# Two-layer graph network on one core: counts' stores issued by ScalarE, transposed loads in two parts, other transfers moved to the last slots of a tile

## What was changed

The constant that divides a tile's transposed load goes from 4 to 2. Each of the two parts has two transposes, one per f16 part of A, and SyncE now issues one in each of slots 1 to 4, where it issued two before; each covers 10 blocks of 128 columns where it covered 5. The counts' store moves from SyncE to ScalarE, which issues it behind its own evictions. The store of finished rows moves from slot 2 to slot 5, the load of the next rows of x from slot 5 to slot 7, and the two transposes of second-layer weights from slot 6 to slots 6 and 7. TensorE waits for a part once in four slots where it waited once in two.

```diff
@@ -31,7 +31,7 @@
     PRE = 2
     PQ = PRE * QPT
     UA, UB, QB = 2, 1, 64
-    PARTS = 4
+    PARTS = 2
     BT = 4
     CS = P + 3 * SB
     SS = 8 * CS
@@ -457,24 +457,22 @@
             def store_quad(n, s):
 
                 sp.wait_ge(win_lo, n + 1)
-                sp.dma_start(c_dram[bass.ds(n, 1)].rearrange("a w p n -> p (a w) n"), c_stage(s)).then_inc(st_out[s], 16)
                 for q in range(2):
                     sp.dma_start(a_dram[q, bass.ds(n, 1)].rearrange("a w p n -> p (a w) n"),
                                  a_stage(s)[:, q]).then_inc(st_out[s], 16)
 
             a_rows = [a_dram[q].rearrange("g w (r k) n -> (g w r) (k n)", r=R) for q in range(2)]
 
-            def load_weights(td, e, j, summed=0):
-
-                if j == 0:
+            def load_weights(td, e, j, q, summed=0):
+
+                if j == q == 0:
                     for s in range(2):
                         sp.wait_ge(st_out[s], 3 * 16 * (QPT // 2) * (td + 1))
 
                     need(sp, agg_ready, summed)
                 k0, k1 = j * T // PARTS, (j + 1) * T // PARTS
-                for q in range(2):
-                    sp.dma_start_transpose(wts(e)[:, q, k0:k1, :],
-                                           a_rows[q][bass.ds(td * P, P), k0 * P:k1 * P]).then_inc(a_in[e][j], 16)
+                sp.dma_start_transpose(wts(e)[:, q, k0:k1, :],
+                                       a_rows[q][bass.ds(td * P, P), k0 * P:k1 * P]).then_inc(a_in[e][j], 16)
 
             for w in range(PQ):
                 for g in W1_AT.get(w + STEP0, ()):
@@ -489,19 +487,18 @@
                 if w + STEP0 == TABLE_AT + 1:
                     sp.wait_ge(own_ready, len(OWN_AT))
                     sp.wait_ge(table_ready, 2)
-                    for j in range(PARTS):
-                        load_weights(0, 0, j)
+                    for j in range(2 * PARTS):
+                        load_weights(0, 0, j // 2, j % 2)
             sp.wait_ge(sup_out, T)
             sp.dma_start(xt[:, 0, :], x[0:P, :]).then_inc(xt_in[0], 16)
             store_quad(PQ - 1, (PQ - 1) % 2)
             for k in range(2):
                 sp.wait_ge(w_out[k], 16 * KD)
 
-            def load_w1(f):
-
-                for q in range(2):
-                    at = bass.ds(f * P, P)
-                    sp.dma_start_transpose(wmat[:, q, :, at], w_dram[q, at, :]).then_inc(w1_in, 16)
+            def load_w1(f, q):
+
+                at = bass.ds(f * P, P)
+                sp.dma_start_transpose(wmat[:, q, :, at], w_dram[q, at, :]).then_inc(w1_in, 16)
 
             def store_x1(i, e, rows_n=P):
                 td = 2 * i + e
@@ -521,14 +518,14 @@
 
                 td = 2 * i + e
                 for q in range(QPT):
-                    if 1 <= q <= PARTS:
-                        load_weights(td + 1, 1 - e, q - 1, td)
-                    if q == QPT - 2 and e == 1 and before != 2:
-                        load_w1(i - 1)
+                    if 1 <= q <= 2 * PARTS:
+                        load_weights(td + 1, 1 - e, (q - 1) // 2, (q - 1) % 2, td)
+                    if q >= QPT - 2 and e == 1 and before != 2:
+                        load_w1(i - 1, q - (QPT - 2))
                     store_quad(QPT * (td + PRE) + q, q % 2)
-                    if q == 2 and before:
+                    if q == 5 and before:
                         store_x1(i - 1 + e, 1 - e)
-                    if q == 5:
+                    if q == 7:
                         load_rows_of_next(i, e, before=before)
 
             def load_counts(c, j):
@@ -555,8 +552,8 @@
                 first_layer(i, 0)
                 first_layer(i, 1)
             last = T // 2 - 1
-            for j in range(PARTS):
-                load_weights(T - 1, 1, j, T - PRE)
+            for j in range(2 * PARTS):
+                load_weights(T - 1, 1, j // 2, j % 2, T - PRE)
             store_x1(last - 1, 1)
             load_rows_of_next(last, 0, LAST)
             sp.wait_ge(win_sum, NQ)
@@ -1345,6 +1342,8 @@
                 act.activation(c_stage(s), sums[:, :, 0:SB], ACT.Copy)
                 act.activation(a_stage(s)[:, 0], sums[:, :, SB:2 * SB], ACT.Copy, scale=A_DOWN)
                 act.activation(a_stage(s)[:, 2], sums[:, :, 2 * SB:3 * SB], ACT.Copy, scale=A_DOWN).then_inc(win_act, 1)
+                act.wait_ge(win_act, n + 1)
+                act.dma_start(c_dram[bass.ds(n, 1)].rearrange("a w p n -> p (a w) n"), c_stage(s)).then_inc(st_out[s], 16)
 
             def STORED(n, s):
 
@@ -1682,8 +1681,8 @@
             def dense(i, e, g):
 
                 td = 2 * i + e
-                if g % 2 == 0:
-                    pe.wait_ge(a_in[e][g // 2], 32 * (i + 1))
+                if g % (QPT // PARTS) == 0:
+                    pe.wait_ge(a_in[e][g // (QPT // PARTS)], 32 * (i + 1))
                 if g == 0:
 
                     pe.wait_ge(x1_ready, td - 1 + X1_FROM)
```

## The computation

```python
h = jnp.maximum(_layernorm(x), 0.0)
support = jnp.matmul(h, W0)                                   # 2500 x 1024
x = x + segment_sum(support[src] * edge_weight[:, None], dst, 2500)
h = jnp.maximum(_layernorm(x), 0.0)
h = jnp.einsum('nd,od->no', h, W1) + b1                       # with self loops:
deg = jnp.zeros(2500).at[row].add(1.0)
norm = (deg ** -0.5)[row] * (deg ** -0.5)[col]
x = x + segment_sum(norm[:, None] * h[col], row, 2500)
```

## Baseline

| | |
|---|---|
| median of the timed executions | 1601.11 us |
| the profiled execution, its time / its span | 1603.71 us / 1601.9 us |
| TensorE, VectorE, ScalarE, GpSimd busy | 93%, 59%, 28%, 19% |
| the chain that ended last: SyncE's queue, of it L476 | 17%, 9% |
| 367.65 to 570.0 us (quads of eight matmuls): TensorE busy, granted clock, DMA share | 198.18 of 202.35 us, 0.98, 0.72 |
| 570.0 to 974.0 us (quads of four): the same | 369.27 of 404.00 us, 0.96, 0.73 |
| 700 to 904 us: ScalarE idle before L1345 for an A store to land | 50.9 us in 18 waits |
| start of the 15 matmuls of L1691 in two successive slots | 857.44 and 861.08 us, 3.64 us apart |
| the 15 matmuls of L1691 just after a turn of the loop, and later in the tile | 5.57 us, 3.40 us |

### Its profile

The page is one execution under the profiler, slowest core; times in us unless marked ns, Lnnn a source line. Parts: engine busy times, 40 slices in busy tenths (PEclk is TensorE's granted clock), DMA queues, the critical chain, the costliest instruction groups (busy, mean ns, idle before and its releaser), DMA issues.

```text
span 1601.9 us, 24635 instructions
## 1 busy us (share of the span) xinstructions
PE 1482.0 (93%) x7584; PEld 775.0 (48%) x7585; DVE 948.6 (59%) x1710; ACT 450.5 (28%) x883; POOL 299.7 (19%) x576
## 2 busy tenths in 40 slices
PE   3887899998999998989889899789999999999999
PEld 2444455554554543444444444234645545546445
DVE  5885765557786755656446561499456456355442
ACT  5655444532222222222222220272102003002000
POOL 2134523232332322222222230000000000001000
PEclk9998899999999999999999999899999999999999
DMA  7201321136667787677776777661612403304102
GB/s 286 106 26 43 123 65 26 26 59 126 141 150 152 159 158 158 143 156 168 153 166 142 157 166 152 243 202 29 194 37 72 160 1 114 119 1 138 43 1 77
DMA packets 416879, 185.64 MB, mean 116 GB/s; under 512 B 382152, under 2 KB 399068, under 8 KB 416744
## 3 DMA queue, kind: packets, MB, share of 16 engines
q1 hardware_dynamic: 416744, 184.05, 45.7%
HBM read 76.45 MB, written 77.11 MB: 96 GB/s over the span
## 4 chain that ended last, share of the span: by engine, by line
PE 58%; SPq 17%; DVE 8%; issue 7%; DMA 6%; ACT 3%; DVEq 1%; ACTq 1%; POOL 0%; POOLq 0%
PE pair L1786 21%; PE pair L1842 13%; PE pair L1582 11%; SPq L476 9%; PE pair L1691 6%; PE pair L1594 4%; SPq L462 4%; DMA a_scratch<-area 3%; SPq L460 2%; DVE slots L974 1%; DVE area L1037 1%; DMA wstage<-c_scratch 1%; PE pair L1646 1%; PE pair L1565 1%; DVE slots L977 1%
## 5 line engine op out<-in xcount | busy, mean ns | idle before, releaser
L1691 PE MATMUL pair<-h,area 128*128 128x512 f16 x2400 | 559.6, 388 | 2.7 <-issue 2.5
L1691 PEld LDWEIGHTS pair<-h,area 128*128 128x128 f16 x2400 | 237.8, 100 | 270.9 <-issue 30.7
L1786 PE MATMUL pair<-area,h 128*128 128x500 f16 x1600 | 342.4, 376 | 6.4 <-DVE h L1231 6.3
L1786 PEld LDWEIGHTS pair<-area,h 128*128 128x128 f16 x1600 | 156.2, 98 | 191.9 <-issue 11.6
L719 POOL TENSOR_TENSOR deg_acc<-deg_acc,area 128x320 f32<-128x320 f32 x160 | 141.6, 885 | 435.5 <-ACT area L1347 435.5
L1594 PE MATMUL pair<-slots 128*128 128x240 f16 x1124 | 151.7, 275 | 64.7 <-DVE slots L978 47.6
L1842 PE MATMUL pair<-wmat,area 128*125 128x512 f16 x960 | 209.0, 379 | 0.0
L1345 ACT ACTIVATE area<-pair 128x320 f32<-128x320 f32 x160 | 70.0, 438 | 470.7 <-PE pair L1594 338.8
L1037 DVE SCALAR_TENSOR_TENSOR area<-pair,area 128x320 f16<-128x320 f32 x160 | 78.1, 488 | 159.0 <-ACT area L1347 158.4
L1594 PEld LDWEIGHTS pair<-slots 128*128 128x128 f16 x1124 | 110.3, 100 | 118.2 <-DVE slots L978 63.7
L1842 PEld LDWEIGHTS pair<-wmat,area 128*125 128x125 f16 x960 | 130.6, 136 | 75.5
(11 more groups left out here) (247 smaller groups left out, 1225.7 us busy)
## 6 DMA issues: line engine op xcount, KB each, us to landing
c_scratch<-area SPq DMA_DIRECT2D x160, 160.0 KB, 2.1
a_scratch<-area SPq DMA_DIRECT2D x320, 80.0 KB, 2.2
xt<-in_x SPq DMA_DIRECT2D x19, 512.0 KB, 3.8
x_scratch<-xt SPq DMA_DIRECT2D x19, 512.0 KB, 3.2
xt<-x_scratch SPq DMA_DIRECT2D x20, 448.0 KB
out_x<-xt SPq DMA_DIRECT2D x19, 448.0 KB
wstage<-c_scratch SPq DMA_DIRECT2D x17, 500.0 KB, 4.4
slots<-c_scratch SPq DMA_DIRECT2D x17, 500.0 KB, 5.5
```

The lines of the kernel that those rows point to most:

```text
L1691: last = pe.matmul(sum_pair(e)[:, half * H:(half + 1) * H], wts(e)[:, q, k, :], hpart(k, r)[:, half * H:(half + 1) * H], start=k == q == r ...
L1786: ins = pe.matmul(sums_of(c, f), hpart(k, q)[:, f * P:(f + 1) * P], counts, start=first and q == 0, stop=last and q == 1, skip_group_check ...
```

## Measured

Faster: a run takes 2.6% less time than it did.

The kernel after takes 1559.69 us (median of four, 1557.0 to 1560.9), the kernel before 1601.32 us beside it; the ratio is 0.9735 with a 95% interval of 0.9717 to 0.9753. That is 41.6 us less. The profiled execution took 1557.0 us, with a span of 1555.2 us.

What follows compares the result with a forecast made beforehand. The first layer's loop was taken as bound by TensorE plus what SyncE's queue adds. Six rounds give 36 us, earlier rounds 2, the support stage may lose 1: 37 us, so 1564 us, 8 times in 10 between 1552 and 1584 us.

Steps and rivals of the forecast that it cites:

- SyncE's slots bind the loop.: First layer's loop, slots 1 to 4: SyncE's issue takes 3.99 us before gaps, about 4.4 us shown, against TensorE's 3.64 us.
- A transpose of 10 blocks issues in about 1.4 us, from 1.36 us for one of 8.: SyncE, slots 1 to 4: one such transpose, A's stores (0.97 us) and gaps make a slot below 3 us.
- A round of two tiles keeps 1.6 us for VectorE's turn and 1.5 us for ScalarE, 61.4 us in all.: Later loop: of 9.2 us lost per 67.4 us round, these stay; about 6 us return in each of six rounds, 36 us.
- The 8.5 us: From TensorE's step of slot 6 through VectorE's turn to new one-hots; TensorE has 6.9 us of work to cover it.
- The moved transfers fit in slots that have room.: First layer's loop: the slots receiving the moved transfers have room for them; no separate size given.
- Earlier rounds give 2 us.: Earlier three rounds of the loop, with TensorE busy 198.18 of 202.35 us, give 2 us.
- The support stage may lose 1 us.: Support stage, where ScalarE is fuller: a possible loss of 1 us.
- The way to the other side: DMA engines at 0.73 and ScalarE's own issue delay landings more than SyncE gains: 1608 us; slower by over 0.2%: chance 0.04.

## Looking back

### Why the prediction was right, and where it was not

The main cause: SyncE's issue time in slots 1 to 4 of a tile set the pace of the first layer's loop, and the change takes it below TensorE's. Before, a slot issued two transposes, the counts' store and A's stores for 4.57 us (from 852.74 to 857.31 us) beside 3.64 us of TensorE; after, one transpose of 1.33 us and A's stores fit, and ScalarE's waits for A's stores fell from 131.9 to 5.6 us. Four added stores of 128 bytes a slot, issue time with hardly any data, brought a slot back to 4.61 us and cost 25.3 us (1563.8 to 1589.1 us), where the kernel before took 1600.4 us beside them. The gain needs a second thing, which I had not priced: the moved transfers, put back alone, cost 17.4 us (1581.1 us). The kernels of the experiments read a register count by a bounded load. In this form the kernel after took 1563.8 us instead of 1559.7 us, and the costs given here are counted from 1563.8 us.

- *The time.* Forecast 1564 us (1552 to 1584), a gain of 37 us; measured 1559.7 us, a gain of 41.6 us.
- *SyncE's slots bind the loop.* Right, as above; a slot of the queue took 4.57 us where the forecast had read about 4.4 us. Over four rounds of two tiles SyncE's queue had 44% of the chain that ended last before, and no part of it that shows after.
- *A transpose of 10 blocks issues in about 1.4 us, from 1.36 us for one of 8.* Right: 1.33 us median, where one of 5 blocks took 1.20 us. The issue is paid by the instruction, so half as many of double size cut it from about 9.6 to 5.3 us a tile (8 times 1.20 and 4 times 1.33).
- *A round of two tiles keeps 1.6 us for VectorE's turn and 1.5 us for ScalarE, 61.4 us in all.* The sum was right, 61.48 us measured, and 24.0 us came from four rounds, as forecast. Its parts were not: ScalarE's issue of 0.38 us was hidden, and ScalarE no longer waited for anything but TensorE in those rounds. The 8.5 us from which I took the 1.6 us stand in no row. Of the 3.2 us a round that stay beside sixteen slots of 3.64 us, TensorE is idle for 2.4 us, nearly all of it at VectorE's turn of 3.1 to 3.5 us, and 0.8 us are slower matmuls. And of the 6.0 us a round that came back, 3.8 us were idle time and 2.2 us were matmuls that now run at a higher granted clock (0.96 before, 0.99 after), which my sum held without naming it.
- *The moved transfers fit in slots that have room.* This is the step that failed: I took the moves for neutral and put the whole gain down to issue time. The moves of the rows' load and of one of the two transposes keep these out of the DMA engines when VectorE's loop turns. With all the moves undone, the rows' load and both second-weight transposes ahead of the turn, it took 4.3 to 5.3 us instead of 3.2 to 3.7 us in the last four rounds; the rows' transfers alone cost 15.4 us (1579.2 us), the pair of transposes alone 8.7 us (1572.5 us). The store of the finished rows went the other way, to 3.5 us ahead of the turn (801.95 and 805.46 us), and no run tells its share from the load's. That the forecast came out right is luck in this part: the kernel has the moves, and the same sum for the kernel without them would have been too low by 13 us (with the form's 4 us taken off) to 17 us.
- *Earlier rounds give 2 us.* Undersized. The stretch up to the fourth turn gave 12.9 us where my terms make 8 us (2 for three earlier rounds, 6 for one later round). The last stretch gave 8.1 us, where 6 were forecast. These two carry the gain beyond 37 us. I took TensorE's busy time for a floor, and it was not: in the first of these stretches its idle time fell by 6.3 us, from 8.6 to 2.3 us, and its busy time by 6.6 us, from 258.7 to 252.1 us, as the granted clock rose from 0.97 to 0.99 (about 2 us of the 6.6 are ten matmuls fewer in the stretch). Over the whole loop, with the same matmuls, busy time gave 17.0 of the 45.0 us.
- *The support stage may lose 1 us.* It lost none: 367.65 us both times.
- *The way to the other side*, landings late from full DMA engines: landings did get slower, the counts' store from 2.1 to 2.9 us and A's from 2.2 to 2.4 us in the median, but hardly anything waits for them: ScalarE 5.6 us in the whole run.

The turn's length follows what is in the DMA engines, and the rows show what comes just before it ends. Each turn has one packet of 8 KB of a queue that the profile calls instruction. In the last four turns of all eleven kernels it started 1.0 to 4.2 us after VectorE stopped, and VectorE went on 1.1 to 1.7 us after its end. So what varies is the time until this packet. With the rows' transfers put back, it stood here in a turn of 4.69 us that began at 828.65 us (DMA queues from 831.20 to 831.70 us: packets, MB, share of 16 engines):

```profile
q1 hardware_dynamic: 634, 0.10, 121.0%
q10 hardware_dynamic: 40, 0.01, 8.3%
q14 instruction: 1, 0.01, 5.2%
```

No row names the engine that this queue serves, so that VectorE waits for its instructions is read from this order of times. The Trainium skill, Runtime: NRT & Kernel Launch, section Instruction fetch mechanics, says that a taken branch out of the fetched window forces a DMA fetch before execution can go on. The runs agree as far as they go: with the same instructions in VectorE's loop, its turn took 3.0 to 5.6 us in the mean, by the transfers around it.

In the kernel before this was masked: its turn took 3.63 us. That SyncE's lag had moved both the turn and the burst is my reading. With SyncE relieved only, by the counts' move alone, the turns took 5.3 to 6.1 us, and the kernel gained under 10 us. So the parts don't add up one by one. From 1601.3 us the transposes alone reach 1578.2 us, the counts' store alone 1591.8 us, the moves alone 1594.3 us, all three 1563.8 us, all in the form with the bounded load, which by itself costs 4.1 us on the kernel after.

What stays open: the form's cost on the kernel before, so the exact worth of each part alone; the shares of the rows' store and the rows' load; and what holds the instruction packet back while other transfers are in flight.

### What to carry to other kernels

Count a DMA queue's issue time slot by slot against the engine that it feeds, not over the whole tile: this queue had time to spare over a tile and was late in four slots of it. Fewer and larger transposes are the cheap cure, since doubling one added 0.13 us to its issue. Then look at where each loop turns, and keep large transfers out of the DMA engines at that moment; a relief of the queue can otherwise leave the turn in a burst and lose much of what it won. And don't take a busy time for a floor where the granted clock is below 1: here over a third of what four rounds won was the same matmuls at a higher clock.

### What the runs showed of the hardware

- A transposed load issued in 1.20, 1.36 and 1.33 us in the median for 5, 8 and 10 blocks of 128 columns, and landed after 2.9, 4.6 and 3.8 us.
- The turn of VectorE's loop is not a constant: single turns in the later rounds took 2.86 to 6.85 us, over kernels whose VectorE loop is the same.
- The granted clock fell behind the turns that left TensorE idle for 4.4 to 5.2 us (0.58 to 0.78 over the next 15 matmuls, 4.33 to 5.77 us instead of 3.4 us). Behind idle times of 1.72, 2.02 and 2.07 us it stayed at 1.00, behind one of 2.24 us it fell to 0.75.
- Issue itself can stretch. With the counts' store alone moved, the two second-weight transposes ahead of a turn issued in 4.08 us, at a DMA share of 0.97; in the kernel before they took 2.96 us, at 0.89. That the transfers in flight are the reason is my reading:

```profile
831.01 0.37 SPq L515 DMA_DIRECT2D xt<-in_x  x1
...
831.55 4.08 SPq L503 DMA_TRANSPOSE wmat<-w_scratch  x2
...
835.90 6.19 SPq L461 DMA_DIRECT2D a_scratch<-area  x4
```
- Reading one register count per quad on ScalarE, and the overfull windows' counts on VectorE and TensorE, by a bounded load cost 4.1 us in all, most of it in the support stage.
